# Moving the Newton step, the integer conversions and the row counter of the router stage from VectorE to GpSimd

### What is the reference?

```python
xn = _layernorm(x, axis=-1)
x = x + gnn(xn, ...) + mix(xn[None], ...)[0]
x = x + ffn(_layernorm(x, axis=-1)[None], ...)[0]

def _layernorm(x, axis=-1, eps=1e-05):
    m = jnp.mean(x, axis=axis, keepdims=True)
    v = jnp.var(x, axis=axis, keepdims=True)
    return (x - m) / jnp.sqrt(v + eps)

# ffn
logits = xf @ switch_w.T + switch_b
probs = jax.nn.softmax(logits, axis=-1)
route_probs = jnp.max(probs, axis=-1)
routes = jnp.argmax(probs, axis=-1)
oh = jax.nn.one_hot(routes, E, dtype=jnp.int32)
pos = jnp.take_along_axis(jnp.cumsum(oh, axis=0), routes[:, None], axis=1)[:, 0] - 1
capacity = int(CAPACITY_FACTOR * N / E)
keep = pos < capacity
```

### What does the change do?

GpSimd takes over four small pieces of VectorE's work, each once for four tiles: the Newton step, the conversion of the row numbers (`token_i`) and of the slots (`slot_i`) to integers, and the step of the row counter (`rowid`). For the Newton step VectorE prepares the variance times -1/2 by one more instruction, beside the variance that it wrote before, since GpSimd works here by tensors alone; two constant tensors (1.5 and the counter's step) are set ahead of the loop. GpSimd's power now comes at lag 11 at the head of its step, where it came at lag 10 after the addition of the queries; the slots come at lag 15 between that addition and the biases. VectorE keeps the slot arithmetic in floating point, joined to `queue` at lag 14. The product of mean and deviation stays on VectorE and moves to lag 12.

```diff
 # ahead of the loops, on VectorE
+            nc.vector.memset(quad_rows[:, :], float(QUAD * ROWS))
+            nc.vector.memset(three_half[:, :], 1.5).then_inc(line_set, 1)

 # GpSimd
-            def start_rstds(q, r):
+            def x1_rstds(q, r):
                 if r % QUAD:
                     return
                 b = r // QUAD % 2
                 pool.wait_ge(v4_set, q * (RING // QUAD) + (r // QUAD + 1))
-                nc.gpsimd.tensor_tensor(r4[:, b, :], veps4[:, b, :], minus_half[:, :], ALU.pow).then_inc(r4_set, 1)
+                settle()
+                chain.link(nc.gpsimd.tensor_tensor(r4[:, b, :], veps4[:, b, :], minus_half[:, :], ALU.pow))
+                chain.link(nc.gpsimd.tensor_tensor(newt4[:, :], r4[:, b, :], r4[:, b, :], ALU.mult))
+                chain.link(nc.gpsimd.tensor_tensor(newt4[:, :], newt4[:, :], half_var[:, b, :], ALU.mult))
+                chain.link(nc.gpsimd.tensor_tensor(newt4[:, :], newt4[:, :], three_half[:, :], ALU.add))
+                nc.gpsimd.tensor_tensor(x1row[:, r:r + QUAD, D], r4[:, b, :], newt4[:, :], ALU.mult).then_inc(ln_set, 1)
+
+            def slots(q, r):
+                if r % QUAD:
+                    return
+                t, b = q * RING + r, r // QUAD % 2
+                if not isinstance(t, int) or t >= 2 * QUAD:
+                    pool.wait_ge(tok_store[b], q * (16 * RING // 2) + 16 * QUAD * (r // 8))
+                    settle()
+                pool.wait_ge(queue_set, q * (RING // QUAD) + (r // QUAD + 1))
+                settle()
+                nc.gpsimd.tensor_copy(token_i[:, b, :], rowid[:, :])
+                nc.gpsimd.tensor_copy(slot_i[:, b, :], slot4[:, :]).then_inc(slot_set, 1)
+                chain.link(nc.gpsimd.tensor_tensor(rowid[:, :], rowid[:, :], quad_rows[:, :], ALU.add))

-            in_step(pool, NT, RING, [(add_q, 3), (start_rstds, 10), (add_biases, 0), (send_tokens, 16)])
+            pool.wait_ge(line_set, 1)
+            in_step(pool, NT, RING, [(x1_rstds, 11), (add_q, 3), (slots, 15), (add_biases, 0), (send_tokens, 16)],
+                    chain=chain, links=POOL_LINKS4, lead=2)

 # VectorE
                 chain.link(last)
+                nc.vector.tensor_scalar(half_var[:, b, :], mv4[:, b, :, 1], EPS, -0.5, ALU.add, ALU.mult)
                 nc.vector.tensor_scalar(veps4[:, b, :], mv4[:, b, :, 1], EPS, None, ALU.add).then_inc(v4_set, 1)

-            def x1_rstds(q, r):
+            def x1_shifts(q, r):
                 if r % QUAD:
                     return
-                b = r // QUAD % 2
-                dve.wait_ge(r4_set, q * QUADS + (r // QUAD + 1))
-                chain.link(nc.vector.tensor_tensor(newt4[:, :], r4[:, b, :], r4[:, b, :], ALU.mult))
-                chain.link(nc.vector.tensor_tensor(newt4[:, :], newt4[:, :], veps4[:, b, :], ALU.mult))
-                chain.link(nc.vector.tensor_scalar(newt4[:, :], newt4[:, :], -0.5, 1.5, ALU.mult, ALU.add))
-                chain.link(nc.vector.tensor_tensor(x1row[:, r:r + QUAD, D], r4[:, b, :], newt4[:, :], ALU.mult))
-                chain.link(nc.vector.scalar_tensor_tensor(out=x1row[:, r:r + QUAD, D + 1], in0=mv4[:, b, :, 0], scalar=-1.0,
+                chain.link(nc.vector.scalar_tensor_tensor(out=x1row[:, r:r + QUAD, D + 1], in0=mv4[:, r // QUAD % 2, :, 0], scalar=-1.0,
                                                           in1=x1row[:, r:r + QUAD, D], op0=ALU.mult, op1=ALU.mult))

             def take_logits(q, r):
                 if r % QUAD:
                     return
+                dve.wait_ge(ln_set, q * QUADS + (r // QUAD + 1))
                 dve.wait_ge(rt_bank, q * RING + (r + QUAD))

                 chain.link(nc.vector.tensor_tensor(rank4[:, :, :], rank4[:, :, :], onehot[:, b, :, :], ALU.mult))
                 chain.link(nc.vector.tensor_reduce(queued[:, :], rank4[:, :, :], AX.X, ALU.add))
-
-            def slots(q, r):
-                if r % QUAD:
-                    return
-                b = r // QUAD % 2
-                if not isinstance(q, int) or q * RING + r >= 2 * QUAD:
-                    dve.wait_ge(tok_store[b], q * (16 * RING // 2) + 16 * QUAD * (r // 8))
-                nc.vector.tensor_copy(token_i[:, b, :], rowid[:, :])
+                if not (isinstance(q, int) and q == 0 and r == 0):
+                    dve.wait_ge(slot_set, q * QUADS + r // QUAD)
                 nc.vector.tensor_scalar(full4[:, :], queued[:, :], float(CAP), float(FAR), ALU.is_ge, ALU.mult)
                 chain.link(nc.vector.scalar_tensor_tensor(out=slot4[:, :], in0=down4[:, b, :], scalar=float(-SLOTS * P),
                                                           in1=queued[:, :], op0=ALU.mult, op1=ALU.add))
-                nc.vector.tensor_scalar(rowid[:, :], rowid[:, :], float(QUAD * ROWS), None, ALU.add)
-                nc.vector.scalar_tensor_tensor(out=slot_i[:, b, :], in0=slot4[:, :], scalar=float(EXPERTS * SLOTS * P),
-                                               in1=full4[:, :], op0=ALU.add, op1=ALU.add).then_inc(slot_set, 1)
+                nc.vector.scalar_tensor_tensor(out=slot4[:, :], in0=slot4[:, :], scalar=float(EXPERTS * SLOTS * P), in1=full4[:, :],
+                                               op0=ALU.add, op1=ALU.add).then_inc(queue_set, 1)

             in_step(dve, NT, RING, [
                 (residual, 6), (take_logits, 12), (take_ranks, 14), (largest_y, 1), (o_low, 4), (q_low, 1), (attend, 2), (x1_stats, 6), (x1_variances, 10),
-                (choose, 12), (queue, 14), (x1_rstds, 11), (probabilities, 13), (slots, 15), (log_sum_out, 5)],
+                (choose, 12), (queue, 14), (x1_shifts, 12), (probabilities, 13), (log_sum_out, 5)],
                 chain=chain, links=LINKS4, lead=2)
```

More of the change, by code:

```diff
@@ L385, in gps_layer @@
         newt4 = place("newt4", [ROWS, QUAD])
+        half_var = place("half_var", [ROWS, 2, QUAD])
+        three_half = place("three_half", [ROWS, QUAD])
+        quad_rows = place("quad_rows", [ROWS, QUAD])
         x1T = place("x1T", [P, 2, DC, ROWS])
@@ L614, in gps_layer @@
         v4_set = sem("v4_set")
-        r4_set = sem("r4_set")
+        ln_set = sem("ln_set")
+        queue_set = sem("queue_set")
+        line_set = sem("line_set")
         lg_taken = sem("lg_taken")
@@ L645, in gps_layer @@
         CONSTS = 6
-        LINKS4 = 16 + 4 * 18
+        LINKS4 = 16 + 4 * 14
         DVE_LINKS = 2 + 4
+        POOL_LINKS4 = 4 * (4 + 1)
         PAIRS = MACROS // 2
```

### What did one profiled run look like?

The page is one execution under the profiler, slowest core; times in us unless marked ns, Lnnn a source line. Parts: engine busy times, 40 slices in busy tenths (PEclk is TensorE's granted clock), DMA queues, the critical chain, the costliest instruction groups (busy, mean ns, idle before and its releaser), DMA issues.

```text
span 3386.9 us, 48840 instructions
## 1 busy us (share of the span) xinstructions
PE 3102.3 (92%) x15371; PEld 2517.2 (74%) x15371; DVE 2002.2 (59%) x3908; ACT 1245.5 (37%) x2949; POOL 1765.2 (52%) x1484
## 2 busy tenths in 40 slices
PE   5999999999998999859999996776999899969998
PEld 4777788888876888647777774555878787858887
DVE  6644244344363333337777864545899899956765
ACT  3333343343330111135555543332333343434443
POOL 3655333333242444438887854443665666645554
PEclk9999999999998999979999998886998998879999
DMA  5554555455433121066666454434466665446553
GB/s 157 142 142 87 166 200 181 165 199 182 152 129 123 63 79 68 11 167 211 220 203 192 125 153 133 130 95 128 131 167 148 163 152 153 147 127 195 174 181 109
DMA packets 200348, 495.49 MB, mean 146 GB/s; under 512 B 57262, under 2 KB 57358, under 8 KB 189964
## 3 DMA queue, kind: packets, MB, share of 16 engines
q1 hardware_dynamic: 107732, 329.97, 31.7%
q10 hardware_dynamic: 46408, 94.41, 9.4%
q0 software_dynamic: 46080, 69.67, 7.3%
HBM read 275.23 MB, written 230.40 MB: 149 GB/s over the span
## 4 chain that ended last, share of the span: by engine, by line
PE 60%; issue 14%; POOL 10%; DVE 9%; DMA 5%; ACT 1%; POOLq 0%; DVEq 0%; SPq 0%; ACTq 0%
PE bank L437 18%; PE bank L439 18%; PE bank L438 17%; POOL kbuf L1097 2%; DMA att_bc<-in_L_gnn_att_dst 1%; DMA xn<-in_x 1%; PE bank L2387 1%; POOL h1l L953 1%; POOL kl L1106 1%; POOL k_total L1101 1%; PE bank L2379 1%; PE bank L2081 1%; POOL token_of_slot L1162 1%; DVE newt L1951 1%; PE bank L2343 1%
## 5 line engine op out<-in xcount | busy, mean ns | idle before, releaser
L953 POOL TENSOR_TENSOR h1l<-relu,h1h 128x500 fp32r<-128x500 f32 x160 | 268.0, 1682 | 324.7 <-ACT h1h L1251 309.2
L1364 ACT ACTIVATE kbuf<-kbuf,kq_max 125x64 f32<-125x64 f32 x640 | 161.7, 335 | 289.9 <-DVE kq_max L1800 289.7
L437 PE MATMUL bank<-W2h,h1h 128*125 128x512 f32 x640 | 259.4, 405 | 8.5 <-POOL h1l L953 8.3
L437 PE MATMUL bank<-xTh,W1h 128*128 128x500 f32 x640 | 252.5, 395 | 6.2 <-ACT h1h L1251 4.8
L439 PE MATMUL bank<-W2h,h1l 128*125 128x512 f32 x640 | 254.3, 397 | 0.0
L438 PE MATMUL bank<-W2l,h1h 128*125 128x512 f32 x640 | 254.2, 397 | 0.0
L439 PE MATMUL bank<-xTh,W1l 128*128 128x500 f32 x640 | 252.7, 395 | 0.0
L438 PE MATMUL bank<-xTl,W1h 128*128 128x500 f32 x640 | 249.5, 390 | 0.0
L1097 POOL TENSOR_TENSOR kbuf<-kbuf,kq_rec 125x512 f32<-125x512 f32 x80 | 132.2, 1652 | 164.7 <-DVE kq_rec L1807 164.3
L1249 ACT ACTIVATE relu<-bank,b_col 128x500 f32<-128x500 f32 x160 | 108.5, 678 | 268.8 <-PE bank L439 237.1
L1532 DVE TENSOR_TENSOR xTl<-bank,xTh 128x500 fp32r<-128x500 f32 x80 | 50.7, 674 | 225.8 <-ACT xTh L1216 225.7
(11 more groups left out here) (373 smaller groups left out, 9459.5 us busy)
## 6 DMA issues: line engine op xcount, KB each, us to landing
xt_hi_table<-xTh SPq DMA_DIRECT2D x20, 1000.0 KB
xt_lo_table<-xTl SPq DMA_DIRECT2D x20, 1000.0 KB
y_table<-y2o ACTq DMA_DIRECT2D x80, 250.0 KB
kTh<-xt_hi_table SPq DMA_DIRECT2D x20, 1000.0 KB, 7.0
kTl<-xt_lo_table SPq DMA_DIRECT2D x20, 1000.0 KB, 10.2
q_table<-qbuf ACTq DMA_DIRECT2D x80, 250.0 KB
x_table<-x1row ACTq DMA_DIRECT2D x20, 903.0 KB
xn<-in_x SPq DMA_DIRECT2D x20, 896.0 KB
```

The costliest lines, as they stand in the source:

```text
L437: nc.tensor.matmul(out_, ah, bh, start=first and n == 0, stop=False)
L953: nc.gpsimd.tensor_tensor(h1l[:, f, :], relu[:, f % 2, :], h1h[:, f, :].bitcast(F32), ALU.subtract).then_inc(h_lo, 1)
L1364: ins = nc.scalar.activation(buf[:, k, h * HD:(h + 1) * HD], buf[:, k, h * HD:(h + 1) * HD], ACT.Exp, bias=kq_max[:, b, n, h:h + 1])
```

### How long did it take before?

| | before |
|---|---|
| median of three runs | 3397.26 us (3396.63 to 3399.69) |
| time of the profiled execution | 3388.64 us |
| span of the profile | 3386.9 us |
| TensorE (PE) busy | 3102.3 us, 92% of the span |
| TensorE weight loads (PEld) busy | 2517.2 us, 74% |
| VectorE (DVE) busy | 2002.2 us, 59% |
| GpSimd (POOL) busy | 1765.2 us, 52% |
| ScalarE (ACT) busy | 1245.5 us, 37% |

### What was predicted before the run?

The prediction took VectorE to set the router stage's pace, with TensorE close behind and capping the gain. Twenty groups at about 2.2 us gave 44 us saved, so 3353 us, range 3325 to 3390.

### Did it help?

The changed kernel takes 3318.02 us (median of four, 3314.06 to 3322.19), against 3396.95 us of the kernel before in the same comparison.

What follows compares the result with a forecast made beforehand.

Steps and rivals of the forecast that it cites:

- VectorE as the pace, and the holds: Router stage: VectorE, busy 92.34 of a hundred us, sets the pace; small instructions of 1212 to 1929 ns are held by GpSimd.
- VectorE's net relief: Router stage: about 5.5 us leave each group, one short instruction comes, holds may be inherited; net 3.5 to 5 us.
- What TensorE leaves of it: Router stage: TensorE, idle an estimated 2 to 2.5 us of a group, catches the rest; about 2.2 us a group gained.
- The new place of the power: GpSimd's step in the router stage: it no longer stands idle 5.7 us of each group until the variances come.
- GpSimd as the new pace: Router stage: small GpSimd instructions cost 1041 ns each, 7.3 us fill the group; kernel about 3415 us, chance of slower 0.11.

### Why the prediction had the direction right and the size too small

**The main cause.** In the router stage TensorE waited for VectorE, and VectorE was late because GpSimd held its small instructions. With GpSimd's three big additions left out of the old kernel, a 125x4 multiplication on VectorE took 144 ns instead of 1929 and a conversion 170 instead of 1603, and the kernel took 3315 us. The change takes such instructions off VectorE (2002.2 us of busy time became 1930.6), above all the 8.6 us a group that stood right ahead of the logits, and TensorE's wait for the logits (25.2 us in the loop) goes to nothing. Then TensorE sets the pace, at a granted clock of 0.98 over the loop where it was 0.90. A group of four tiles takes 27.5 us on average instead of 31.4, and 20 times 3.9 us is 78 of the 79 us. Whether VectorE's total or its time ahead of the logits counts more is open, as both fell together in every kernel above TensorE's floor.

**VectorE as the pace, and the holds: right.** The prediction took VectorE as the pace because it was busy for 92.34 of a hundred microseconds. That VectorE held TensorE up is borne out; the sign for it was weak, as VectorE is busy for 91.09 in the changed kernel, where TensorE sets the pace. The prediction read the durations of 1.2 to 1.9 us on 125x4 elements as VectorE being held while GpSimd works; the kernel without GpSimd's additions shows it, as none of these instructions took over 170 ns on average there. The Trainium skill, in "SBUF — State Buffer", section "Who interferes with whom", says that a VectorE instruction with two inputs in SBUF, or a copy, cast or `tensor_scalar` in a two-port mode, contends with GpSimd for a pair of ports that one of them holds for a whole instruction. The trace agrees on who is held: small reductions and instructions with one input in a bank kept their 0.2 us (the first reduction of the logits 220 ns before and after, logits from the bank 208 ns before, 221 ns after). On the length of a hold the measurement decides: it reached 3.46 us across three GpSimd instructions of 1.2 to 1.3 us.

**VectorE's net relief: about right.** It was put at 3.5 to 5 us a group. Measured: (2002.2 - 1930.6)/20 = 3.6 us over the whole kernel, at the lower end. The way there differed. The comparison with the capacity did not inherit the hold of the conversion (1595 ns before, 170 after); instructions further on did: the one-hot comparison went from 936 to 2639 ns, the first logit addition from 922 to 1518, and the last scalar operation of the probabilities from 170 to 1143.

**What TensorE leaves of it: the step that failed.** Although it gave VectorE a relief of 3.5 to 5 us, the prediction took TensorE's idle time, 2 to 2.5 us of a group, as all that could be gained, and so counted 2.2 us a group. Measured: 3.9 us. The idle time itself was well put: TensorE was busy for 488.35 of the 520 us of the loop, which leaves 2.0 us a group. The mistake was to take the busy 96.24 us in a hundred as work that cannot shrink. The granted clock there was 0.90. In one group, for instance, it fell to 0.50 at a wait of 2.95 us for the logits and stayed there over two windows of 4.1 us in which TensorE was busy throughout, doing half as much: matmuls of 128x130 started 0.21 us apart (2544.65 and 2544.86 us) where they had started 0.11 us apart (2533.18 and 2533.29 us). At full clock the same work is 96.24 x 0.90 = 86.6 us of a hundred, or 28.1 us of a group of 32.5 us (520/16, without the short groups at the stage's end), an estimate from that one stretch. The floor that the kernel without GpSimd's additions showed is 27.7 us, at a clock of 1.00. The spans of the two profiled kernels differ by 66.5 us (3386.9 and 3320.4). Of these, 40.1 us are TensorE's busy time, which fell from 3102.3 to 3062.2 us with the same 15371 matmuls, and only 26.4 us are idle time. The Trainium skill, in "TensorE: Matmul & The Clock Gate", section "What's actually happening", says that the clock has two levels, that the lower one is the default, and that activity releases it. The trace agrees, with 1.00 and 0.50 as the levels and the fall shown here in the window of the wait.

**The new place of the power: named but not priced.** The prediction said that GpSimd would no longer stand idle for 5.7 us of a group until the variances come, and gave it no number. In the changed kernel it still stood idle for 40.0/15 = 2.7 us. With this edit alone (the power at lag 11 at the head of the step, all arithmetic left on VectorE) the kernel took 3357 us, 40 us less than before. GpSimd's wait shrank, and several of VectorE's small instructions got shorter: the first of the Newton step took 482 ns instead of 1929. The parts do not add: the Newton step together with this place took 3313 us, the slots alone 3333 us, and both 3318 us, since TensorE's floor caps them. Moving the slots on top of the Newton step brought nothing that can be measured.

**GpSimd as the new pace: it did not come.** The strongest way to a slower kernel had each small GpSimd instruction at the 1041 ns of the power. They took 189 to 204 ns on average, so seven of them are 1.4 us a group. The prediction's estimate of 4 us for them was too high, and no row stood behind it; GpSimd's busy time grew by 30.7 us in all, 30.7/20 = 1.5 us a group.

### What carries over to other kernels?

Before a busy TensorE is taken as a floor, multiply its busy time by the granted clock of the same stretch: what is missing to the full clock can come back when the waits go (here 28.1 us a group by this estimate, 27.7 measured). A small VectorE instruction whose maximum is many times its minimum (143 and 2162 ns here) may be held, and a run without GpSimd's work shows whether it is. Its time is freed by moving it, but the hold can move on to the next instruction that can be held; price the sum over all of them, and look at which of them stand right ahead of what another engine waits for. When a change has several parts, price each against the next engine's floor, because the last parts may be worth nothing.

### What did the runs show that was not expected?

A hold can outlast the GpSimd instruction beside which it began. The capacity comparison of the old kernel started at 2535.38 us beside the scatter of row numbers and ended at 2538.8, after the scatter and two further additions of GpSimd, in the first pause of 0.18 us in which GpSimd waited for its own result. The changed kernel shows the same at another instruction:

```profile
2537.36 1.23 POOL L1186 DMA_INDIRECT token_of_slot<-token_i,slot_i  x1 [0.19 <-issue]
...
2537.80 3.46 DVE L2012 TENSOR_TENSOR onehot<-down,down 125x64 bf16<-125x64 f32 x1
2538.63 1.29 POOL L1147 TENSOR_TENSOR attn<-attn,q_in 125x512 f32<-125x512 f32 x1
2539.86 1.30 POOL L1177 TENSOR_TENSOR y_in<-y_in,b_bc 125x512 f32<-125x512 f32 x1
2541.18 0.15 DVE L1978 SCALAR_TENSOR_TENSOR x1row<-mv,x1row 125x4 f32<-125x4 f32 x1
2541.34 1.30 POOL L1180 TENSOR_TENSOR x_in<-x_in,y_in 125x512 f32<-125x512 f32 x1 [0.18 <-POOL y_in L1177]
```

Three GpSimd instructions pass, and VectorE's ends at 2541.2, in the pause before the fourth. So the length of a hold can be the way to GpSimd's next pause, up to 3.46 us here, and not the rest of one GpSimd instruction of 1.3 us. It is not always so. In the old kernel the first logit addition (920 ns in the median, 206 at least) ended where one GpSimd addition followed the other without a pause:

```profile
2543.82 1.26 POOL L1141 TENSOR_TENSOR attn<-attn,q_in 125x512 f32<-125x512 f32 x1 [1.42 <-DVE attn L1922]
...
2544.24 0.92 DVE L1981 TENSOR_TENSOR logit<-logit,sb_bc 125x64 f32<-125x64 f32 x1
...
2545.04 1.26 POOL L1153 TENSOR_TENSOR y_in<-y_in,b_bc 125x512 f32<-125x512 f32 x1
```

The first multiplication of the Newton step, held for 2.12 us from 2531.29 us in the same kernel, passed the same place in GpSimd's step. What decides between the two is not shown. Whether a pause put between GpSimd's instructions would shorten the holds was not tried.
